# The last layer's constants, indices and gates on other engines, and negated maxima in the first attention

### Which function is being tuned?

```python
xn = _layernorm(x)
# L1 mixer: binarized weights, 16 heads of 8
att = softmax(einsum('bhtd,bhsd->bhts', q, k) * scale)
y = einsum('bhts,bhsd->bhtd', att, v)          # then projected by Wp
# L3 mixer: a selective scan over 256 tokens, 256 channels, 16 states
h = exp(dt * A) * h + (dt * uc) * B;  y = h @ C + uc * D_param
# L3 feed-forward: top-2 of 8 experts, each with room for 256 tokens
gate_logits, expert_indices = top_k(x @ hash_kernel, 2)
gate_weights = softmax(gate_logits)
token_priority = cumsum(expert_mask_flat, axis=0)
valid = (token_priority > 0) & (token_priority <= capacity)
output = sum_k gate_k * expert_k(x)            # only where valid
```

### What does the change do?

In the first attention the maximum's instruction negates and writes into one of two `neg_max` buffers itself; NM is gone, and TensorE waits for the S1 units instead. The reciprocals stay in fp32 and R is four fp32 matmuls with an fp32 table; cast and subtraction are gone. Ahead of the attention VectorE clears the second buffer and widens the table once.

In the last layer part of the constants is made on VectorE ahead of the norm's last step, the rest on GpSimd after the second attention; `A`'s exponential moves ahead of the third layer's feed-forward on ScalarE. Eight logit matmuls, two projections, eight logit matmuls replace the sixteen in one piece. The token numbers are stored as integer indices from zero, and empty slots hold 4096, which the scatter leaves out, so that the instructions of iteration 18 are gone; the DRAM slots are zeroed last, after GpSimd has written 4096 into `zeros`. The gates are made by a logarithm and an exponential on ScalarE and two products on GpSimd, in iteration 14.

```diff
-        ... S2.6 S1.7 PV2 S2.7 NM Y
+        ... S2.6 S1.7 PV2 S2.7 Y
 # attn_pe, MT
-                        pe.wait_ge(*A.at("nm_done", b + 1))
+                        if l == 1:
+                            pe.wait_ge(*A.at("s1_done", (b + 1) * UNITS))
 # attn_pe, R
+                            if l == 1:
+                                mm = pe.matmul(ONE[:, n * P:(n + 1) * P], spread32[:, n * P:(n + 1) * P], rec_t, start=True, stop=True)
+                                continue
 # attn_dve
+                step(dve.memset(neg_maxes[1], 0.0))
+                step(dve.tensor_copy(spread32, spread16[:, :]))
+                            dve.reciprocal(rec_t, ONE[:, 0:P]).then_inc(A["d_done"], 1)
+                            continue
-                            dve.tensor_reduce(row_max[1 - par]..., AX_X, ALU.max)
+                            dve.tensor_reduce(firsts..., AX_X, ALU.max, negate=True)
 # l3_pe
             for t in range(NT):
                 xn_wait(pe, 3, t // 4)
+                if t == NT // 2:
+                    project(0, 0, 0)
+                    project(1, 0, 1)
                 mm = pe.matmul(ps[:, 4, t * E3:(t + 1) * E3], xn[:, t * P:(t + 1) * P], W3("hash"), ...)
 # l3_act
             act.activation(r31["m1"], r31["m2"], ACT.Exp, scale=-1.0).then_inc(M["gexp"], 1)
+            act.wait_ge(M["gexp"], 1)
+            act.activation(r31["c1"], r31["m1"], ACT.Ln, bias=1.0).then_inc(M["gexp"], 1)
+            act.wait_ge(M["gexp"], 2)
+            act.activation(gates3[:, 0, :], r31["c1"], ACT.Exp, scale=-1.0).then_inc(M["gexp"], 1)
 # l3_dve
-            step(dve.tensor_scalar(r31["c1"], r31["m1"], 1.0, None, ALU.add))
-            step(dve.reciprocal(gates[:, 0, :], r31["c1"]))
-            step(dve.tensor_tensor(gates[:, 1, :], gates[:, 0, :], r31["m1"], ALU.mult))
-            dve.tensor_tensor(gates, gates, ok, ALU.mult).then_inc(M["gates"], 1)
-                if i == UP_SLOT:
-                    ...
-                        step(dve.tensor_scalar(slot[:, k, :], ids, 0.0, 2.0 * TOK, ALU.is_equal, ALU.mult))
-                        ins = dve.scalar_tensor_tensor(idx_g[:, k, :], ids, -1.0, slot[:, k, :], ALU.add, ALU.add)
 # l3_pool
+                if i == XE_SLOT:
+                    pool.wait_ge(M["gexp"], 3)
+                    pool.tensor_tensor(gates3[:, 1, :], gates3[:, 0, :], r31["m1"], ALU.mult).then_inc(M["gates"], 1)
+                    pool.wait_ge(M["gates"], 1)
+                    pool.tensor_tensor(gates3, gates3, r3k["ok"], ALU.mult).then_inc(M["gates"], 1)
 # engines' programs
+            pool.wait_ge(S3["zeroed"], 16 * 5)
+            pool.memset(no_token, 2 * TOK).then_inc(S3["zero"], 1)
             attn_pool(pool, 2, ASEMS[1])
+            l3_constants_pool(pool)
             attn_act(act, 2, ASEMS[1])
+            act.wait_ge(S3["w3_in"], 16)
+            act.activation(negA[:, :], W3("A_log"), ACT.Exp).then_inc(S3["aexp"], 1)
-            norm_dve(dve, 3)
+            norm_dve(dve, 3, lambda: l3_constants_dve(dve))
```

More of the change, by code:

```diff
@@ L1549, in build @@
         gates3 = r3k["gates"]
-        idx_s, idx_g = (take_wa(2 * NT).bitcast(U32).rearrange("p (k t) -> p k t", k=2) for _ in range(2))
+        idx_s = take_wa(2 * NT).bitcast(U32).rearrange("p (k t) -> p k t", k=2)
         exp_in = [nc.dram_tensor(f"exp_in{k}", (SLOTS, ROW), F32, kind="Internal").ap() for k in range(2)]
@@ L1556, in build @@
         xe = [t.rearrange("p (t d) -> p t d", d=ROW) for t in halves_xe]
+        xe_token = [t.bitcast(U32).rearrange("p (t d) -> p t d", d=ROW)[:, :, P:P + 1] for t in halves_xe]
         xe_t = xn
@@ L1583, in l3_pe @@
             pe.wait_ge(M["w3_in"], 16)
-            for t in range(NT):
-                xn_wait(pe, 3, t // 4)
-                mm = pe.matmul(ps[:, 4, t * E3:(t + 1) * E3], xn[:, t * P:(t + 1) * P], W3("hash"), start=True, stop=True)
-            mm.then_inc(M["lg"], 1)
             def project(bank, c, j):
@@ L1608, in project_dt @@
                     .then_inc(M["dt_ps"], 1)
-            project(0, 0, 0)
-            project(1, 0, 1)
+            for t in range(NT):
+                xn_wait(pe, 3, t // 4)
+                if t == NT // 2:
+                    project(0, 0, 0)
+                    project(1, 0, 1)
+                mm = pe.matmul(ps[:, 4, t * E3:(t + 1) * E3], xn[:, t * P:(t + 1) * P], W3("hash"), start=True, stop=True)
+            mm.then_inc(M["lg"], 1)
             project(2, 1, 0)
@@ L1929, in experts @@
                             act.wait_ge(M["comb"], t - 1)
-                        act.wait_ge(M["gates"], 1)
+                        act.wait_ge(M["gates"], 2)
                         act.activation(dg[2 * t % 4], ident, ACT.Copy, scale=gates3[:, 0, t:t + 1])
@@ L1964, in l3_act, with l3_constants_dve, l3_constants_pool @@
                 experts(i)
+        ZEROED3 = 8
+        def l3_constants_dve(dve):
+            dve.wait_ge(S3["aexp"], 1)
+            dve.tensor_scalar(negA[:, :], negA[:, :], -1.0, None, ALU.mult).then_inc(S3["consts"], 1)
+            for k in range(NB):
+                ins = dve.tensor_scalar(dD[:, k, :], ident, W3("D3")[:, k:k + 1], None, ALU.mult)
+            ins.then_inc(S3["consts"], 1)
+            first = W3("token")[:, 0:1].broadcast_to([P, NT])
+            dve_step(dve, dve.scalar_tensor_tensor(r31["m1"], first, 16.0 * P - 1.0, W3("token"), ALU.mult, ALU.add))
+            dve_step(dve, dve.tensor_scalar(x_token, r31["m1"], 1.0 / P, -float(NT), ALU.mult, ALU.add))
+        def l3_constants_pool(pool):
+            pool.wait_ge(*ASEMS[1].at("y_done", BATCH))
+            pool.memset(e12, 1.0).then_inc(S3["zero"], 1)
+            pool.wait_ge(S3["zero"], 3)
+            pool.memset(first12[:, :, :, 0:1], 0.0).then_inc(S3["zero"], 1)
+            pool.wait_ge(S3["zero"], 4)
+            pool.memset(shift_ket[:, :, :, 0:1], 0.0).then_inc(S3["zero"], 1)
+            pool.wait_ge(S3["zero"], 5)
+            pool.memset(bc_parts[96:128, :], 0.0).then_inc(S3["zero"], 1)
+            pool.wait_ge(S3["zero"], 6)
+            pool.memset(dtr[0], 0.0).then_inc(S3["zero"], 1)
+            pool.wait_ge(S3["zero"], 7)
+            pool.memset(dtr[1], 0.0).then_inc(S3["zero"], 1)
+            pool.wait_ge(S3["zero"], ZEROED3)
         def l3_dve(dve):
@@ L1969, in l3_dve @@
             xn_wait(dve, 3)
-            dve.wait_ge(M["w3_in"], 16)
-            dve.wait_ge(M["aexp"], 1)
-            dve.tensor_scalar(negA[:, :], negA[:, :], -1.0, None, ALU.mult).then_inc(M["consts"], 1)
-            for k in range(NB):
-                ins = dve.tensor_scalar(dD[:, k, :], ident, W3("D3")[:, k:k + 1], None, ALU.mult)
-            ins.then_inc(M["consts"], 1)
-            dve.memset(bc_parts[96:128, :], 0.0).then_inc(M["consts"], 1)
-            first = W3("token")[:, 0:1].broadcast_to([P, NT])
-            step(dve.scalar_tensor_tensor(r31["m1"], first, 16.0 * P - 1.0, W3("token"), ALU.mult, ALU.add))
-            step(dve.tensor_scalar(x_nat[:, :, P], r31["m1"], 1.0 / P, 1.0 - NT, ALU.mult, ALU.add))
-            dve.memset(dtr[0], 0.0)
-            dve.memset(dtr[1], 0.0).then_inc(M["consts"], 1)
-            step(dve.memset(e12, 1.0))
-            step(dve.memset(first12[:, :, :, 0:1], 0.0))
-            step(dve.memset(shift_ket[:, :, :, 0:1], 0.0))
+            dve.wait_ge(M["zero"], ZEROED3)
             dve.wait_ge(M["lg"], 1)
@@ L2005, in l3_dve @@
             taps(0, 0, 0)
-            slot, dest, ok, gates = (r3k[n] for n in ("slot", "dest", "ok", "gates"))
+            slot, dest, ok = (r3k[n] for n in ("slot", "dest", "ok"))
             by_e = lambda t: t.rearrange("p (k t e) -> p k t e", k=2, e=E3)
@@ L2264, in _ @@
                 sp_.dma_start(rows1[:, a:min(a + SLOTS, width)], zeros[:, 0:min(SLOTS, width - a)]).then_inc(S3["zeroed"], 16)
+            sp_.wait_ge(S3["zero"], 2)
+            for k in range(2):
+                sp_.dma_start(exp_in[k].rearrange("(p r) d -> p (r d)", p=P), zeros).then_inc(S3["zeroed"], 16)
             def key_rows(l):
```

41 lines of the change are left out of this document (21 added, 20 removed).

### Where does the old version spend its time?

The page is one execution under the profiler, slowest core; times in us unless marked ns, Lnnn a source line. Parts: engine busy times, 40 slices in busy tenths (PEclk is TensorE's granted clock), DMA queues, the critical chain, the costliest instruction groups (busy, mean ns, idle before and its releaser), DMA issues.

```text
span 861.8 us, 13274 instructions
## 1 busy us (share of the span) xinstructions
PE 717.6 (83%) x4720; PEld 357.5 (41%) x4720; DVE 672.2 (78%) x1331; ACT 502.1 (58%) x732; POOL 383.1 (44%) x376
## 2 busy tenths in 40 slices
PE   6987896888887995887999998995676788988997
PEld 2333552343434773432444453351222344444453
DVE  3988379799954773788898943489999989989996
ACT  5796352777783552662666663568454374554573
POOL 0000205466671662520100000007999999998962
PEclk9997796899998997895999998988899999999999
DMA  9500000000016114600000000114446544545441
GB/s 354 251 1 0 4 0 1 2 20 21 31 34 199 41 41 160 178 2 1 2 3 2 2 3 0 67 56 134 159 156 240 176 152 147 184 147 195 156 155 49
DMA packets 30433, 75.97 MB, mean 88 GB/s; under 512 B 4335, under 2 KB 14008, under 8 KB 29344
## 3 DMA queue, kind: packets, MB, share of 16 engines
q1 hardware_dynamic: 26048, 67.41, 23.0%
q0 software_dynamic: 4320, 7.72, 2.6%
HBM read 59.28 MB, written 17.01 MB: 89 GB/s over the span
## 4 chain that ended last, share of the span: by engine, by line
DVE 33%; PE 32%; issue 15%; ACT 13%; DMA 4%; POOL 2%; SPq 1%; DVEq 0%; POOLq 0%; ACTq 0%
DVE band L2068 5%; DVE arena L2061 5%; DVE ttr_out L939 4%; DVE xq L939 4%; PE ps L749 3%; DVE arena L925 3%; PE ps L295 2%; PE ps L1367 2%; DVE arena L908 1%; PE ps L727 1%; POOL arena L2146 1%; PE ps L708 1%; ACT ps L1944 1%; ACT arena L816 1%; PE ps L614 1%
## 5 line engine op out<-in xcount | busy, mean ns | idle before, releaser
L2061 DVE TENSOR_TENSOR_SCAN arena<-ps,arena 128x1024 f32<-128x1024 f32 x64 | 146.6, 2291 | 16.9 <-ACT ps L1944 9.7
L816 ACT ACTIVATE arena<-ps 128x1024 f32<-128x1024 f32 x128 | 124.5, 1025 | 42.2 <-PE ps L738 25.6
L1944 ACT ACTIVATE ps<-arena,negA 128x1024 f32<-128x1024 f32 x64 | 71.6, 1118 | 106.0 <-DVE arena L2061 105.3
L1780 PE MATMUL ps<-band,w 128*128 128x512 f32 x256 | 121.4, 598 | 0.0
L925 DVE TENSOR_REDUCE arena<-ps 128x4 f32<-128x1024 f32 x64 | 76.0, 1218 | 12.2 <-PE ps L716 11.2
L993 POOL COPY arena<-arena 128x128 f32<-128x128 f32 x32 | 8.5, 297 | 157.2 <-PE ps L749 139.4
L2068 DVE TENSOR_TENSOR band<-arena,ps 128x1024 f32<-128x1024 f32 x64 | 76.5, 1196 | 2.3 <-PE ps L1666 2.3
L2146 POOL TENSOR_TENSOR arena<-arena,gate 128x1024 f32<-128x1024 f32 x32 | 75.4, 2361 | 5.1 <-DMA gate<-b_dram 3.0
L2146 POOL TENSOR_TENSOR arena<-arena 128x1024 f32<-128x1024 f32 x32 | 75.1, 2362 | 1.7 <-DVE arena L2061 1.2
L2111 POOL DMA_INDIRECT exp_in<-wf,wa x32 | 32.2, 1007 | 95.6 <-DVE wa L2021 88.1
L1666 PE MATMUL ps<-xq,sel 128*128 128x512 bf16 x128 | 39.0, 387 | 42.0 <-DVE band L2068 40.1
(11 more groups left out here) (395 smaller groups left out, 1650.9 us busy)
## 6 DMA issues: line engine op xcount, KB each, us to landing
gate<-b_dram SPq DMA_DIRECT2D x32, 512.0 KB, 3.9
arena<-b_dram SPq DMA_DIRECT2D x32, 512.0 KB, 4.6
wf<-pack1f_dram SPq DMA_DIRECT2D x1, 3076.0 KB, 15.5
wf<-bias_rows SPq DMA_DIRECT2D x1, 3072.0 KB, 15.4
exp_in<-band SPq DMA_DIRECT2D x2, 1032.0 KB, 19.1
exp_out<-band SPq DMA_DIRECT2D x2, 1024.0 KB, 21.0
e_in<-band SPq DMA_DIRECT2D x2, 1024.0 KB, 25.8
arena<-e_out SPq DMA_DIRECT2D x4, 512.0 KB, 5.7
```

What stands on the lines that cost most here:

```text
L816: act.activation(probs[g % 2][:, 2 * pr:2 * pr + 2, :, :].rearrange("p h k n -> p (h k n)"), PAIRS[l][("S2", i, b)], ACT.Exp).then_inc(A[" ...
L1780: mm = pe.matmul(ps[:, j, :], ident, hc[i % 2][:, j * CH:(j + 1) * CH], start=False, stop=True, skip_group_check=True)
L1944: act.activation(dA_ps, dt3[:, cb, hf * HALF:(hf + 1) * HALF], ACT.Exp, scale=negA[:, cb * STATE + n:cb * STATE + n + 1]).then_inc(M["dA"], 1)
L2061: dve.tensor_tensor_scan(hst[i % 2], dA_ps, dbu[i % 4], 0.0, ALU.mult, ALU.add).then_inc(M["scan"], 1)
```

### How long did it take before?

| | us |
|---|---|
| median of 3 runs (lowest, highest) | 867.77 (866.83, 868.18) |
| the profiled execution | 863.56 |
| its span, first to last instruction | 861.8 |
| busy: TensorE / VectorE | 717.6 (83%) / 672.2 (78%) |
| busy: ScalarE / GpSimd | 502.1 (58%) / 383.1 (44%) |

### What was expected?

VectorE was taken as fullest in the first attention, TensorE close behind; VectorE, then GpSimd, in the last layer. Savings of 4.2 + 1.4 + 3.1 = 8.7 us from the 867.77 median gave 859.1, range 853.5 to 864.0.

### What happened to the run time?

Change in run time: -1.7%.

| | before | the change |
|---|---|---|
| median, us (lowest to highest) | 867.3 (865.81 to 868.18), 4 runs | 853.59 (850.88 to 854.71), 4 runs |
| ratio, 95% interval | | 0.983 (0.9813 to 0.9848) |
| median of more executions: before beside the experiments, the change here and below | 867.05, 51 runs | 854.1, 10 runs |
| the profiled execution: time, span | 863.56, 861.8 | 854.71, 852.9 |

The change is 1.7% faster. The forecast was 859.1, its range 853.5 to 864.0; 0.983 of the 867.77 from which it started is 853.0, so the gain lies just beyond the range and is over one and a half times the 8.7 forecast. (The experiments ran on four chips; the kernel before has a median of 866.8 to 867.9 on each.) The two profiled executions, however, are only 8.85 apart. So there are two questions: whether each part gave what the sum says, and where the rest is that the profiled pair doesn't show.

A forecast was written before the change was run, and what follows sets the result against it.

The forecast's parts named there:

- the sum: Whole kernel: 4.2 from the first attention, 1.4 up to the routing and 3.1 in the recurrence save 8.7 us.
- TensorE must then be the bound: First attention: with VectorE relieved, TensorE's work and two remaining waits set six batches at 79.66 instead of 84.01, 4.35 saved.
- 6 x 0.59: First attention: R in fp32 takes 1.14 instead of 0.55, lengthening TensorE's work by 0.59 in each of six batches.
- rival A: First attention: VectorE stays the bound, its 1.88 us per batch count in full, 7.0 more saved, 852.1; chance 0.10.
- Up to the routing: Last layer: constants leave VectorE and logits come in halves, so routing starts 1.4 us earlier, taking the full clock for granted.
- rival B: Last layer: the clock falls during the second half of the logits and GpSimd holds the scans at 2.2; 862.0, chance 0.14.
- Recurrence: Last layer's scans: removed gates give 2.4 and token numbers 2.8, of which GpSimd's products let 3.1 us through.
- The cap: At the 38th scan: GpSimd's lead of 3.84, less 0.64 for its two added products and 0.1, limits VectorE's gain to 3.1.
- GpSimd's 1.9: Between the 30th and 38th scan: VectorE would wait for GpSimd by some 1.9 us in all.
- three signs of a wrong forecast: Steady batch under 12.5 or over 13.6 us; half clock between logits' halves and counts; VectorE never waiting for GpSimd.
- C: First attention: fp32 products bring whole batches to half the clock, making the kernel slower, about 873; chance 0.06.
- D: Whole kernel: the removed time returns as waits for ScalarE and GpSimd, no gain, about 867; chance 0.06.

The follow-up runs named there:

- the products: TensorE products that nobody reads, added ahead of both attentions' first batches and the second's projections: 849.18 us on the changed kernel, 860.74 on the kernel before.
- products behind the units alone: Changed kernel with unread products only behind the units of maxima ahead of each attention's first batch, two per unit in the first, three in the second: 853.75 us.
- products ahead of them as well: Changed kernel with unread products among both attentions' first maxima, in waits ahead of the first's units and ahead of the second's projections: 849.18 us, ratio 0.9797.

### Why was the prediction wrong, by its steps?

**The sum against one execution.** The sum was 8.7; the change is worth 9.8 at an equal clock by the lines, up to 10.5 by the products. That step was short by 1 to 2. The profiled pair's 8.85 agrees better than its parts do, since 2.7 were lost to the clock at the start of the second attention. The larger miss is the step from the profiled execution to the median: the forecast noted that it lay 4.21 below the median and took the same distance for granted behind the change. That distance goes with the clock, 0.928 against 0.919, and the change's profiled execution had no such luck: it lay 0.6 above the median of ten, with its projections partly at the half clock. Beside that the change has a mean clock that is 0.0087 higher, 1.9 to 3.7 us. The sum priced no wait by the clock that it costs, and it took 1.7 us for what a measurement can tell, where the 51 executions of before spread by 10.8.

**"TensorE must then be the bound".** This is the step that failed in the attention, in its size. Busy time of TensorE and two waits that stay do add up to the batch: 11.62 and 1.03 make the 12.65. But TensorE's busy time grew by 0.19 per batch and not by R's 0.59, since units now run side by side, and R's length did not count at all: ScalarE's exponential, which ends with it, is a second path of the same length, and R short by 0.7 left 12.65. So "6 x 0.59" should have been nothing. Of VectorE's 1.88 per batch 1.03 counted at the full clock (12.65 against 13.68 to 13.70), between the forecast's 0.7 and rival A's 1.88. The six batches gave 5.74 for 4.35, the first one nothing for 0.24, the end -0.65 for -0.4; the stage 5.0 in the pair, and 6.7 where the clock stayed up (116.3 for 123.0), for 4.2.

**Up to the routing.** The mechanism was right: 1.87 for 1.4, logits' halves in 1.7 rather than 2.0. The 4.00 that gave the 2.0 was in part at the half clock: where the clock fell later, the same sixteen took 3.64 (the attention's part alone). The full clock that the term took for granted was there, and logits in one piece lost it, as rival B has it.

**Recurrence.** Right in mechanism: gates 2.3 at the first scan and tokens 2.7 at the 20th, then GpSimd late. The cap was mis-sized: 3.84 - 0.64 - 0.1 should have left out the 0.64, since GpSimd made up for its two products in two waits of 0.29 that it had; the forecast read it as without a gap there. Measured from routing to last scan: 3.76 for 3.1. The second scan's wait of 0.5 was not seen; it lay behind the gates.

**Signs.** TensorE's waits of 1.0, R's 1.1, the first scan, the 20th scan and the full clock behind the logits came as named. The steady batch (13.2 to 13.4) and GpSimd's 1.9 did not, and the routing came 3.2 behind the end of the norm's last step rather than 3.6. None of the three signs of a wrong forecast came: they watch the profile, and the larger miss lies between profile and median. The time is nearer rival A's 852.1 than the forecast, but not by A's mechanism: VectorE is busy 10.86 of the 12.65 and waits 0.83 and 0.80 for TensorE. C and D did not come; of B only the place.

### What carries over to other kernels?

Before an engine is called the next bound, follow the chain of waits around one whole period: an engine that is busy for 92% of it may still hold a step that can grow for nothing, because another engine's step beside it takes as long. Compare the profiled execution's clock with those of the timed runs before a sum is carried from one to the other, and look at what a removed wait does to TensorE's clock further on. Idle time of TensorE ahead of a stage that needs it has a price of its own, and useless products there can be worth it; behind the point where the clock has fallen they cost time.

### What did the runs show of the hardware?

- The time of one and the same kernel spread by 10.8 us (859.84 to 870.67, 51 executions), along a line of 0.43 us per 0.001 of the mean granted clock; about the two parallel lines the points scatter with a standard deviation of 0.9 us, the farthest by 2.1. Clock that the added products bought came at 0.22 us per 0.001.
- The granted clock stayed at 0.51 for 13.83 us in which TensorE was busy throughout (products behind the units alone), and at 1.00 for 9.15 us of the same units with products ahead of them as well.
- Two units of four 32-row matmuls each, on different partition strips, ran side by side in three places of the change's batch, two in 0.33 us at 223.06; in others they followed each other, at 0.23 to 0.32 each. What decides it was not tried.
- Four fp32 products of 128 columns took 1.09 where eight fp16 ones took 0.55.
- Small VectorE instructions of 16 columns took 1.1 to 1.9 us in the gates and the token numbers, where others of that size beside them took 0.17 to 0.25. In every profile that has them each one ended 0.03 to 0.04 behind a product of GpSimd that was running when it began (in before 604.73 to 606.66, GpSimd's 604.28 to 606.62). So much of the time that left VectorE there hung on GpSimd's products and not on the instructions' own work; which instructions it meets was not tried.
